# Probabilities and rounded hidden values transposed by DMA in place of TensorE

**Profile.** One profiled execution on the slowest core, in us unless ns is written; L12 is line 12 of the kernel. 1 busy time (PEld: TensorE's weight loads), 2 busy tenths in 40 slices (PEclk: granted clock), 3 DMA queues, 4 the chain that ended last, 5 costly groups with the idle time before them and its releaser, 6 DMA issues.

```text
span 1503.7 us, 21121 instructions; the slowest of 8 cores (1360.2 to 1503.7 us)
## 1 busy us (share of the span) xinstructions
PE 1399.4 (93%) x6658; PEld 641.0 (43%) x6658; DVE 720.3 (48%) x1348; ACT 611.4 (41%) x1017; POOL 179.8 (12%) x162
## 2 busy tenths in 40 slices
PE   0469998999999999999999999999999999999995
PEld 0234443444444444444444444444444444444442
DVE  3898866313343356666666623333333343333331
ACT  2446654033444432322332226444444454444443
POOL 2535300221011101101111100000000000000000
PEclk9999999878888888888888888888888888888887
DMA  9335554426666665555555463211111111111101
GB/s 286 123 105 171 167 164 137 158 80 183 187 205 185 214 178 149 170 166 155 160 172 167 138 187 105 77 36 35 36 36 42 35 56 44 36 36 36 36 29 43
DMA packets 66684, 177.61 MB, mean 118 GB/s; under 512 B 7440, under 2 KB 23824, under 8 KB 66448
## 3 DMA queue, kind: packets, MB, share of 16 engines
q1 hardware_dynamic: 54384, 132.74, 29.9%
q0 software_dynamic: 12192, 43.52, 9.1%
HBM read 142.68 MB, written 33.55 MB: 117 GB/s over the span
## 4 chain that ended last, share of the span: by engine, by line
PE 78%; DMA 1%; ACT 1%; issue 1%; DVE 0%; DVEq 0%; POOL 0%; ACTq 0%; SPq 0%; POOLq 0%
PE pb L608 34%; PE pb L638 34%; PE pb L659 4%; PE pb L623 4%; DMA stg<-w_c 1%; PE pb L650 1%; ACT pr L856 0%; ACT stg L897 0%; ACT ptb L884 0%; DVE wsum L760 0%; ACT ob L866 0%; ACT pr L873 0%; DVE fb L704 0%; DVE xr L843 0%; DVE mx L732 0%
## 5 line engine op out<-in xcount | busy, mean ns | idle before, releaser
L608 PE MATMUL pb<-big,tin 128*128 128x512 bf16 (+1 forms) x2048 | 572.3, 431 | 1.2 <-PEq L166 1.2
L638 PE MATMUL pb<-big,ptb 128*128 128x512 bf16 (+1 forms) x2048 | 567.7, 431 | 1.6 <-ACT ptb L884 1.6
L608 PEld LDWEIGHTS pb<-big,tin 128*128 128x128 bf16 x2048 | 219.4, 108 | 300.7 <-issue 278.1
L638 PEld LDWEIGHTS pb<-big,ptb 128*128 128x128 bf16 x2048 | 211.0, 108 | 242.4 <-issue 222.3
L723 DVE SCALAR_TENSOR_TENSOR fb<-pb,st,stg 128x512 f32<-128x512 f32 x128 | 96.1, 751 | 329.9 <-PE pb L608 329.3
L882 ACT COPY ptb<-pb 128x512 bf16<-128x512 bf16 x128 | 74.8, 584 | 372.9 <-PE pb L623 372.9
L884 ACT ACTIVATE ptb<-pb,st 128x512 bf16<-128x512 f16 x128 | 87.9, 686 | 271.0 <-PE pb L623 270.9
L704 DVE TENSOR_SCALAR_CACHE_REDUCE fb<-pb 128x512 f32<-128x512 f32 x128 | 88.4, 690 | 227.0 <-PE pb L608 224.4
L248 PE MATMUL pb<-xnT,wk 128*128 128x512 bf16 x512 | 120.7, 386 | 2.0 <-ACT xnT L397 2.0
L873 ACT ACTIVATE pr<-fb,st 128x512 f16<-128x512 f32 x128 | 98.3, 802 | 27.8 <-DVE st L745 27.8
L856 ACT ACTIVATE pr<-fb,st 128x512 bf16<-128x512 f32 x128 | 91.7, 717 | 7.6 <-DVE st L712 7.5
(11 more groups left out here) (80 smaller groups left out, 979.7 us busy)
## 6 DMA issues: line engine op xcount, KB each, us to landing
stg<-w_c SPq DMA_DIRECT2D x128, 512.0 KB, 4.8
x<-x_keys SPq DMA_DIRECT2D x32, 512.0 KB, 4.2
tab<-rope_c SPq DMA_DIRECT2D x32, 256.0 KB, 4.5
xr<-x_keys POOLq DMA_DIRECT2D x16, 512.0 KB, 4.6
partial<-xr POOLq DMA_DIRECT2D x16, 512.0 KB, 3.7
xr<-partial POOLq DMA_DIRECT2D x16, 512.0 KB, 5.9
out<-xr POOLq DMA_DIRECT2D x16, 512.0 KB, 3.5
big<-wk_c SPq DMA_DIRECT2D x8, 512.0 KB, 16.7
```

Source lines behind the costliest of these rows:

```text
L608: mm = e.matmul(FB[k % 2][:], tin[t % 2][:, j * 128:(j + 1) * 128], (big0[:, c * 4096 + j * 512:c * 4096 + (j + 1) * 512] if t < 16 else w ...
L638: mm = e.matmul(OB[h][:], ptb[k % 2][:, s * 128:(s + 1) * 128], (big1[:, c * 4096 + s * 1024 + h * 512:c * 4096 + s * 1024 + (h + 1) * 512 ...
```

**Old kernel.**

- time, median of 3 runs: 1359.78 us (1357.28 to 1365.05)
- profiled execution: its time is the span of its slowest core, core 1: 1503.7 us
- spans of cores 0 to 3, mean granted TensorE clock: 1482.6 to 1503.7 us, 0.852 to 0.856
- spans of cores 4 to 7, mean granted TensorE clock: 1360.2 to 1365.0 us, 0.963 to 0.969
- busy share of the span, core 1: PE, VectorE, ScalarE: 93%, 48%, 41%
- chain that ended last: share of PE: 78% (front products 34%, second products 34%)
- DMA, core 1: 177.61 MB, mean 118 GB/s

**Computes.**

```python
xn = _layernorm(x)
# attention
q = q * t + rotate_every_two(q) * t
k = k * t + rotate_every_two(k) * t
probs = softmax(einsum('bsh,bth->bst', q, k) / sqrt(512))
attn = einsum('bst,bth->bsh', probs, v)
# feed-forward: qlinear rounds x to -128..127 by row and w to -1, 0, 1
h = layernorm(xn, gamma, beta)
h = gelu(qlinear(h, w1, b1), approximate=False)
ffn = qlinear(h, w2, b2)
return x + attn + ffn
```

**Patch.** TensorE's transposes of `pr` and ScalarE's evictions of them are gone. Instead ScalarE issues one DMA transpose for each chunk, from `pr` to a new buffer `pt` that holds all 8 chunks of a tile (so the four 128 x 128 blocks of a chunk land side by side). For attention it is issued behind the next chunk's exponential. For the feed-forward tiles VectorE first subtracts the rounding constant, in place in `pr` (`centre`), which the eviction did before. The two PSUM banks that held transposes go to the front products, which now have four; TensorE runs three front products ahead of a tile's second products, and ScalarE's and SyncE's orders are rearranged (SyncE issues the same transfers, one chunk after another; its part and the new semaphores are left out below). The DMA scratch size is set to 8192.

```diff
@@ -56,7 +56,8 @@
 def build_nc():
-    nc = bass.Bass("TRN2", target_bir_lowering=False, detect_race_conditions=False)
+    nc = bass.Bass("TRN2", target_bir_lowering=False, detect_race_conditions=False,
+                   dynamic_dma_scratch_size=8192)
     d = {}
     for name, shape, dt in [
@@ -438,7 +439,7 @@
             wv = sb(es_b, "wv", [128, 8192], BF16)
             fb = sb(es_b, "fb", [128, 4096], F32)
             pr = sb(es_b, "pr", [128, 4096], BF16)
-            ptb = [sb(es_b, f"ptb{i}", [128, 512], BF16) for i in range(2)]
+            pt = sb(es_b, "pt", [128, 4096], BF16)
             ob = sb(es_b, "ob", [128, H], BF16)
             obT = sb(es_b, "obT", [128, H], BF16)
             xr = [sb(es_b, f"xr{i}", [128, H], F32) for i in range(2)]
@@ -455,7 +456,7 @@
             wof = [stg[:, 3584 + i * 256:3584 + (i + 1) * 256].bitcast(F8) for i in range(2)]
             w1s = [big0[:, c * 4096:c * 4096 + 2048].bitcast(F8) for c in range(8)]
             w2s = [big1[:, c * 4096:c * 4096 + 2048].bitcast(F8) for c in range(8)]
-            FB, TB, OB, VB = pb[0:2], pb[2:4], pb[4:6], pb[6:8]
+            FB, OB, VB = pb[0:4], pb[4:6], pb[6:8]
             p_bb = sem("p_bias_loaded")
             p_bbs = sem("p_bias_summed")
...
@@ -598,35 +613,21 @@
                 def _(e):
                     def front(t, c):
                         k = 8 * t + c
-                        if k >= 2:
-                            e.wait_ge(p_fev, k - 1)
+                        if k >= 4:
+                            e.wait_ge(p_fev, k - 3)
                         if c == 0 and t >= 2:
                             e.wait_ge(p_in[t % 2], 16 * (t // 2))
                         if t == 16:
                             e.wait_ge(p_w1[c], 16)
                         for j in range(8):
-                            mm = e.matmul(FB[k % 2][:], tin[t % 2][:, j * 128:(j + 1) * 128],
+                            mm = e.matmul(FB[k % 4][:], tin[t % 2][:, j * 128:(j + 1) * 128],
                                           (big0[:, c * 4096 + j * 512:c * 4096 + (j + 1) * 512] if t < 16
                                            else w1s[c][:, j * 512:(j + 1) * 512]),
                                           start=(j == 0), stop=(j == 7))
                         mm.then_inc(p_f, 1)
-                    def transposes(t, c):
-                        k = 8 * t + c
-                        e.wait_ge(p_p, k + 1)
-                        if k >= 2:
-                            e.wait_ge(p_tev, k - 1)
-                        half = t >= 16
-                        dst = TB[k % 2].bitcast(F16 if half else BF16)
-                        src, ident = (prh, identh) if half else (pr, identb)
-                        for s in range(4):
-                            tr = e.transpose(dst[:, s * 128:(s + 1) * 128],
-                                             src[:, c * 512 + s * 128:c * 512 + (s + 1) * 128], ident[:])
-                        tr.then_inc(p_tr, 1)
-
                     def second(t, c):
-                        k = 8 * t + c
-                        e.wait_ge(p_tev, k + 1)
+                        e.wait_ge(p_tr[c], 16 * (t + 1))
                         if c == 0 and 1 <= t <= 16:
                             e.wait_ge(p_oa, 2 * t)
                         if c == 0 and t > 16:
@@ -635,7 +636,7 @@
                             e.wait_ge(p_w2[c], 16)
                         for s in range(4):
                             for h in range(2):
-                                mm = e.matmul(OB[h][:], ptb[k % 2][:, s * 128:(s + 1) * 128],
+                                mm = e.matmul(OB[h][:], pt[:, c * 512 + s * 128:c * 512 + (s + 1) * 128],
                                               (big1[:, c * 4096 + s * 1024 + h * 512:c * 4096 + s * 1024 + (h + 1) * 512]
                                                if t < 16 else w2s[c][:, s * 1024 + h * 512:s * 1024 + (h + 1) * 512]),
                                               start=(c == 0 and s == 0), stop=(c == 7 and s == 3))
@@ -669,24 +670,21 @@
                             e.wait_ge(p_tot, 1)
                             e.wait_ge(p_wev, 10)
                             e.matmul(VB[0][:, 0:2], onesf[:], stc(TOT, 2), start=True, stop=True).then_inc(p_bc, 1)
+                        if i + 1 < 32:
+                            front(i + 1, 1)
                         if 1 <= i <= 16:
                             out_transposes(i - 1)
-                        if i >= 0:
-                            transposes(i, 0)
                         if i + 1 < 32:
-                            front(i + 1, 1)
+                            front(i + 1, 2)
                         if 1 <= i <= 16:
                             if i == 6:
                                 e.wait_ge(p_mw, 3)
                             out_product(i - 1)
-                        for c in range(1, 8):
-                            if c >= 2 and i + 1 < 32:
-                                front(i + 1, c)
+                        for c in range(8):
                             if i >= 0:
-                                transposes(i, c)
-                                second(i, c - 1)
-                        if i >= 0:
-                            second(i, 7)
+                                second(i, c)
+                            if c + 3 < 8 and i + 1 < 32:
+                                front(i + 1, c + 3)
                 @blk.vector
                 def _(e):
@@ -698,10 +696,10 @@
                         k = 8 * t + c
                         e.wait_ge(p_f, k + 1)
                         if t:
-                            e.wait_ge(p_p, k - 7)
+                            e.wait_ge(p_ex, k - 7)
                         if c == 0 and t:
                             e.wait_ge(p_sm, nm)
-                        e.tensor_scalar(out=fb[:, c * 512:(c + 1) * 512], in0=FB[k % 2][:], scalar1=1.0, scalar2=-3.0e38,
+                        e.tensor_scalar(out=fb[:, c * 512:(c + 1) * 512], in0=FB[k % 4][:], scalar1=1.0, scalar2=-3.0e38,
                                         op0=ALU.mult, op1=ALU.max, accum_out=mx8[:, c:c + 1]).then_inc(p_fev, 1)
                     def row_max(t):
@@ -716,11 +714,14 @@
                     def hidden_evict(t, c):
                         k = 8 * t + c
                         e.wait_ge(p_f, k + 1)
-                        e.wait_ge(p_p, k - 7)
+                        if t == 16:
+                            e.wait_ge(p_ex, k - 7)
+                        else:
+                            e.wait_ge(p_qz, k - 135)
                         if t == 16 and c == 0:
                             e.wait_ge(p_b1, 16)
                             e.wait_ge(p_mw, 3)
-                        e.scalar_tensor_tensor(out=fb[:, c * 512:(c + 1) * 512], in0=FB[k % 2][:],
+                        e.scalar_tensor_tensor(out=fb[:, c * 512:(c + 1) * 512], in0=FB[k % 4][:],
                                                scalar=stc(RQ + t - 16), in1=stg[:, c * 512:(c + 1) * 512], op0=ALU.mult,
                                                op1=ALU.add).then_inc(p_fev, 1)
@@ -746,9 +747,14 @@
                         e.tensor_tensor(out=stc(SC2 + p), in0=stc(HA), in1=stc(MW + 1), op=ALU.mult).then_inc(p_hm, 1)
                         nh += 3
+                    def centre(t, c):
+                        e.wait_ge(p_qz, 8 * (t - 16) + c + 1)
+                        e.tensor_scalar(out=pr[:, c * 512:(c + 1) * 512], in0=prh[:, c * 512:(c + 1) * 512],
+                                        scalar1=-MAGIC, scalar2=None, op0=ALU.add).then_inc(p_ce, 1)
+
                     def softmax_sum(t):
                         nonlocal nl
-                        e.wait_ge(p_p, 8 * t + 8)
+                        e.wait_ge(p_ex, 8 * t + 8)
                         e.reduce_sum(stc(LS), lp[t % 2][:], axis=AX.X).then_inc(p_l, 1)
                         e.wait_ge(p_l, nl + 1)
                         e.reciprocal(stc(RL + t % 2), stc(LS)).then_inc(p_l, 1)
@@ -786,8 +792,11 @@
                                 e.scalar_tensor_tensor(out=xr[j % 2][:, h * 512:(h + 1) * 512], in0=OB[h][:],
                                                        scalar=stc(SC2 + t % 2), in1=xr[j % 2][:, h * 512:(h + 1) * 512],
                                                        op0=ALU.mult, op1=ALU.add).then_inc(p_od, 1)
+                        if i >= 16:
+                            centre(i, 0)
+                            centre(i, 1)
                         for c in range(8):
-                            if c == 2:
+                            if c == 3:
                                 if 1 <= i <= 16:
                                     t = i - 1
                                     e.wait_ge(p_xa, t + 1)
...
@@ -848,14 +861,13 @@
                 def _(e):
                     def exp(t, c):
                         e.wait_ge(p_eb, t + 1)
-                        if c == 0:
-                            if t >= 2:
```

(163 more changed lines are left out.)

**Estimate beforehand.** TensorE was taken to set the pace from the first score tile on; 55 us of transposes and waits of 7.0 and 1.6 us, together 64, give about 1296, plus 16 and 5 makes 1317 us; range 1293 to 1440 us.

**Outcome.** New time over old: 1.121, so slower.

The changed kernel takes 1523.37 us against 1359.78 us, a ratio of 1.121 (95% interval 1.114 to 1.128): slower by about 164 us, where a gain of 43 us was forecast. In the profiled execution the cores of the changed kernel end between 1478.1 and 1534.9 us.

What follows compares the result with a forecast made beforehand.

Steps and rivals of the forecast that it cites:

- ScalarE and VectorE both have room: Both parts: ScalarE loses 256 evictions and gains 256 issues, VectorE gains 128 subtractions; both have room, at no cost.
- a wait of about 1 us in each feed-forward tile: Feed-forward part: a tile's first DMA transpose lands late, about 1 us at each of 16 tiles, 16 us given back.
- the worth of TensorE's transposes: Both parts: 256 x 4 transposes leave TensorE, 256 x 0.216 = 55 us, all on the path.
- 5 us for slower weight staging: Attention part: the DMA engines' share is 0.66 already, so slower weight staging may cost 5 us.
- The rival: DMA transposes one behind the other, 4.1 us against 3.45 us per chunk, set the pace: 1471 us; slower given 0.31.

**Why the prediction was wrong.**

**The step that failed: "ScalarE and VectorE both have room".** The forecast counted what ScalarE loses (256 evictions) and gains (256 issues), found room on it from its busy time (140 of 370 us in the attention part, 78 of 150 us in the feed-forward part), and put no cost on it. But TensorE does not wait for ScalarE's busy share. It waits for one instruction of each attention tile, the eviction of the attention output of the tile before, and the change put that instruction behind eight exponentials and eight transpose issues. An issue holds ScalarE for 1.19 us and counts as idle time in its busy share, which even fell from 41% to 30%. TensorE waited 8.8 us in a typical attention tile, 130 to 142 us in all on each core, where the kernel before waited 15.9 us. **This is the main cause of the slower time.** With the eviction alone moved behind the fourth exponential, and every transpose still issued by ScalarE, the kernel took 1427.15 us instead of 1523.37. How much of the delay is the exponentials' and how much the issues' is told only in part: with half as many issues, each for twice the columns, an attention tile was 2.0 us shorter on the core compared.

**The term that was mis-sized: a wait of about 1 us in each feed-forward tile.** The chain was seen rightly: two evictions, a subtraction, the issue, the landing, against three first products of 5.2 us. The landing was guessed from transfers of 128 and 256 KB that land in 3.0 to 5.0 us. It took 4.8 to 7.9 us on core 0 and 7.2 to 7.8 us in 13 of 14 tiles on the slowest core, because the output store and the load of the next partial rows, 1 MB together, are released by the same evictions. For the 16 us that the forecast put on these waits TensorE waited 46.5 us on core 0 and 65.3 us on the slowest core, and behind about half of the waits on core 0 it ran the next matmuls at the lower clock (2.5 to 3.6 us for eight instead of 1.89). With the store delayed until the first second product was done, the wait was gone in all tiles but the last, the tile took 27.7 us instead of 31.6, and the time was 1458.7 us: the second cause, some 65 us. The Trainium skill, page "DMA: Bandwidth & Descriptors", section "Issuing engines are not separate DMA queues", says that transfers from any issuing engine run on the same 16 DMA engines and interleave. The trace agrees: a store and a load issued by GpSimd held back transposes issued by ScalarE, and delaying them brought the landing of a tile's first transpose, 4.8 to 7.9 us on core 0, down to 2.5 us in 13 of 14 tiles.

**What held: the worth of TensorE's transposes.** From columns, 8 x 0.216 = 1.73 us were expected for each tile. Where nothing else waits, the feed-forward tile goes from 29.41 to 27.63 us, by 1.78 us. With both orders mended the kernel took 1346.78 us, 0.990 (0.985 to 0.994) of the kernel before.

**What the forecast of 5 us for slower weight staging missed.** The forecast took TensorE to set the pace from the first score tile on and put on the path all of the 55 us that the transposes cost it. But in the kernel before, from 270 to 640 us, TensorE was busy for 344.46 of 370 us. With both orders mended, the attention part of the slowest core takes 557.0 us from its first to its last tile, as before (556.7). The eight tiles with weight rounding gain 16 us there. The two tiles around the bulk load of the rounded weights lose 15 us, and the five tiles that wait for weights to be summed gain nothing. The other seven cores lose less in those two tiles, 4 to 8 us, and take 537.2 to 557.0 us for the part, where cores 4 to 7 of the kernel before took 550.5 to 556.7. The DMA engines' share from 640 to 860 us is 0.92, where it was 0.61 on the core shown of before.

**The rival was near in time and wrong in cause.** It had the transposes, one behind the other at 4.1 us each, set the pace of every chunk, for 1471 us. A transpose with little traffic beside it lands in 2.4 to 2.5 us, and on core 0 of the changed kernel the second products waited for one only 17 times in 256 chunks, 16 of them in the feed-forward part, where a tile starts. Nothing there was bound by their rate.

What stays open: the two edits together give back 177 us, and one by one 96 and 65, 161 us in sum. Most of the other 16 us probably lies in the clock: with the store delayed alone, six cores had a granted clock of 0.83 to 0.86 in the attention part and took 649 to 660 us there, where the changed kernel, at 0.89 to 0.90, took 630 to 643 us. No run tells why the clock was lower, or shows the sum without it.

**What to carry to other kernels.**

In these runs ScalarE was occupied for 1.19 us and more by each DMA that it issued, and the profile counts that as idle time: before work is moved onto an in-order engine, find the instruction on it that the bottleneck waits for, and count what will stand ahead of it, issues included. When a DMA takes over a step with a deadline, list which other transfers the same event releases, and issue those after the deadline. Work that leaves the bottleneck engine gained here only in stages that this engine bounds (1.78 us for a feed-forward tile); in the stages that wait for loads, the DMA that replaced it added to the load (a DMA share of 0.92 after 0.61).

**What the runs showed of the hardware that was not expected.**

- A DMA transpose of 128 KB holds the issuing ScalarE for 1.19 us, and one of 256 KB for 1.25 us: the cost is that of an issue, hardly that of its size. Single issues took up to 7.65 us while bulk loads held the DMA engines.
- Transposes cost more DMA time for their bytes. On core 5 of the changed kernel the ScalarE queue moved 33.59 MB in 13.9% of the engines' span of 1534.9 us, which is 6.4 us for 1 MB; SyncE's queue moved 132.74 MB in 29.5%, 3.4 us for 1 MB. Packets were 241 bytes in the mean (33.59 MB in 139264). The Trainium skill, page "Advanced Engine Details and Errata", section "X-Bar Transpose (TRN2)", says that "TRN2 transpose DMAs are as fast as regular DMAs". These rows, of transposes from SBUF to SBUF, do not agree: by busy time a transposed megabyte cost 1.9 times a plain one, contention included. How fast a long stream of transposes runs alone, no run here measures.
- With the DMA engines full (share 1.10 in 19 us, 0.97 in the 27 us behind) the slowest transpose took 25.8 us to land, ten times the 2.4 to 2.5 us that one takes with little traffic beside it.
